# Two transformer layers on one core: the feed-forward's front inside the rope attention, the feed-forward as one block of 128-row steps

## The edit

Three of the four fronts become entries of the planner's order inside the rope attention, each in the parts "lift", "project" and "rows", after the last head group of the row groups 3, 2 and 1. Their reciprocal root is computed on VectorE by a guess from the bits and four Newton steps, where ScalarE's Sqrt stood. The front of row group 0 stays in the feed-forward. The feed-forward is one block of sixteen steps of 128 rows, in the order of row groups 3, 2, 1, 0, with two or three buffers between engines and no barrier between groups; the gated bias is added to x by GpSimd. The decay layer's normalization of row groups 3, 2 and 1 happens in that block, and the decay layer starts its first products in the same order of row groups. Its scratch tiles move into buffers that are kept across the stages. The diff, cut to its core:

```diff
--- before.py
+++ after.py
...
+ROWS_ORDER = (3, 2, 1, 0)
...
+class Feed:
...
+    def lift(self, pe, n, out):
+        g = ROWS_ORDER[n]
+        for k in range(KD):
+            for t in range(GT):
+                last = self.nc.tensor.transpose(out[k][:, t * P:(t + 1) * P],
+                                                self.attn[:, g * GT + t, k * P:(k + 1) * P], self.ident[:])
+            last.then_inc(self.sem["atr"], 1)
+
+    def take_lifted(self, v, n, out):
+        if n:
+            v.wait_ge(self.sem["y"], 2 * n)
+        for k in range(KD):
+            v.wait_ge(self.sem["atr"], KD * n + k + 1)
+            self.nc.vector.tensor_copy(self.aT[:, k, :], out[k][:]).then_inc(self.sem["aT"], 1)
+
+    def project(self, pe, n, out):
+        pe.wait_ge(self.sem["wo"], 16)
+        pe.wait_ge(self.sem["aT"], KD * (n + 1))
+        for t in range(GT):
+            for k in range(KD):
+                last = self.nc.tensor.matmul(out[t // 2][:, (t % 2) * D:(t % 2 + 1) * D],
+                                             self.aT[:, k, t * P:(t + 1) * P], self.wo[:, k, :],
+                                             start=(k == 0), stop=(k == KD - 1))
+            if t % 2:
+                last.then_inc(self.sem["y"], 1)
+
+    def add_rows(self, v, n, out):
+
+        nc, g = self.nc, ROWS_ORDER[n]
+        chain = Chain(v, self.sem["vec"], self.links)
+        if n:
+            chain.settle()
+        for i in range(GT // 2):
+            v.wait_ge(self.sem["y"], 2 * n + i + 1)
+            nc.vector.tensor_tensor(self.upd[:, 2 * i:2 * i + 2, :], out[i][:].rearrange("p (t n) -> p t n", t=2),
+                                    self.gates[:, 0, 0:1, :].to_broadcast([P, 2, D]), ALU.mult)\
+                .then_inc(self.sem["upd"], 1)
+        v.wait_ge(self.sem["upd"], 2 * n + 2)
+        chain.link(nc.vector.tensor_tensor(self.rows(g), self.rows(g), self.upd[:], ALU.add))
+        for t in range(GT):
+            chain.did(nc.vector.bn_stats(self.stats[:, t, :], self.rows(g)[:, t, :]))
+        chain.settle()
+        for t in range(GT):
+            chain.did(nc.vector.bn_aggr(self.mv[:, t, :], self.stats[:, t, :]))
+        chain.settle()
+        chain.link(nc.vector.tensor_scalar(self.root[:], self.mv[:, :, 1], LN_EPS, None, ALU.add))
+        chain.did(nc.vector.tensor_scalar(self.half[:], self.root[:], -0.5, None, ALU.mult))
+        chain.link(nc.vector.tensor_scalar(self.guess[:], self.root[:].bitcast(U32), 1, None,
+                                           ALU.logical_shift_right))
+        chain.link(nc.vector.tensor_scalar(self.rstd[:].bitcast(U32), self.guess[:], -1.0, ROOT_GUESS,
+                                           ALU.mult, ALU.add))
+        for _ in range(4):
+            chain.link(nc.vector.tensor_tensor(self.root[:], self.rstd[:], self.rstd[:], ALU.mult))
+            chain.link(nc.vector.tensor_tensor(self.root[:], self.root[:], self.half[:], ALU.mult))
+            chain.link(nc.vector.scalar_tensor_tensor(self.rstd[:], self.root[:], 1.5, self.rstd[:], ALU.add, ALU.mult))
+        if n:
+            v.wait_ge(self.sem["tr"], n)
+        for t in range(GT):
+            last = nc.vector.tensor_scalar(self.xn[:, t, :], self.rows(g)[:, t, :], self.mv[:, t, 0:1],
+                                           self.rstd[:, t:t + 1], ALU.subtract, ALU.mult)
+        last.then_inc(self.sem["xn"], 1)
+        self.links = chain.n
+
+    def turn(self, pe, n, out):
+        pe.wait_ge(self.sem["xn"], n + 1)
+        for k in range(KD):
+            for t in range(GT):
+                last = self.nc.tensor.transpose(out[k][:, t * P:(t + 1) * P], self.xn[:, t, k * P:(k + 1) * P],
+                                                self.ident[:])
+        last.then_inc(self.sem["tr"], 1)
+
+    def modulate(self, v, n, out):
+        v.wait_ge(self.sem["tr"], n + 1)
+        for k in range(KD):
+            self.nc.vector.tensor_scalar(self.hT(ROWS_ORDER[n])[:, k, :], out[k][:], self.factor[:, k:k + 1],
+                                         self.shift[:, k:k + 1], ALU.mult, ALU.add).then_inc(self.sem["mod"], 1)
...
-BANKS = {"max": 2, "shift": 1, "turn": 1}
+BANKS = {"max": 2, "shift": 1, "turn": 1, "lift": 2, "project": 2, "rows": 2}
+FRONT = ("lift", "project", "rows")
+FRONTS = 3
...
+        if self.front < FRONTS * len(FRONT):
+            s = self.steps.index((HGROUPS - 1, ROWS_ORDER[self.front // len(FRONT)]))
+            if s in self.normed:
+                out["front"] = max(self.banks[1], self.normed[s], self.front_at)
...
+                "front": 0.6}[kind]
...
+        elif kind == "front":
+            n, what = divmod(self.front, len(FRONT))
+            self.order.append((FRONT[what], n))
+            self.pe = at + (0.95, 3.6, 0.95)[what]
+            for _ in range(2):
+                self.dve = max(self.dve, self.pe + self.SEEN) + (0.65, 0.65, 0.8)[what]
+                self.bank_taken(self.dve)
+            self.dve += (0.0, 8.0, 0.0)[what]
+            self.front_at = self.dve + 0.1
+            self.front += 1
...
+                    if entry[0] == "project":
+                        feed.add_rows(v, entry[1], two_banks(at))
+                    if entry[0] == "rows":
+                        v.wait_ge(sem["vg"], HGROUPS)
+                        feed.modulate(v, entry[1], two_banks(at))
...
+                    if entry[0] in FRONT:
+                        out = [take_bank(pe, at + i) for i in range(2)]
+                        if entry[0] == "lift":
+                            pe.wait_ge(sem["norm"], steps.index((HGROUPS - 1, ROWS_ORDER[entry[1]])) + 1)
+                            feed.lift(pe, entry[1], out)
+                        elif entry[0] == "project":
+                            feed.project(pe, entry[1], out)
+                        else:
+                            feed.turn(pe, entry[1], out)
...
+        ROUTE, WTR, BASE, ROWS = bank[2], (bank[3], bank[7]), bank[4:7], bank[0:2]
+        ORDER = [g * GT + t for g in ROWS_ORDER for t in range(GT)]
+        FIRST = GROUPS - 1
...
+                def base(i):
+                    if i >= 3:
+                        pe.wait_ge(sem["res"], i - 2)
+                    if i == 0:
+                        pe.wait_ge(sem["l_wbase"], 16)
+                    t, hT = i % GT, feed.hT(ROWS_ORDER[i // GT])
+                    for k in range(KD):
+                        mm = nc.tensor.matmul(BASE[i % 3][:], hT[:, k, t * P:(t + 1) * P], wbase[:, k, :],
+                                              start=(k == 0), stop=False, skip_group_check=True)
+                    mm.then_inc(sem["base"], 1)
+
+                def turn(i):
+                    pe.wait_ge(sem["wxa"], i + 1)
+                    if i >= 2:
+                        pe.wait_ge(sem["wxaT"], i - 1)
+                    for k in range(KD):
+                        mm = nc.tensor.transpose(WTR[i % 2][:, k * P:(k + 1) * P], wxa[:, i % 2, k * P:(k + 1) * P],
+                                                 ident[:])
+                    mm.then_inc(sem["wtr"], 1)
+
+                def expand(i):
+                    if i == 0:
+                        pe.wait_ge(sem["l_wexp"], 16)
+                    pe.wait_ge(sem["wxaT"], i + 1)
+                    for k in range(KD):
+                        mm = nc.tensor.matmul(BASE[i % 3][:, 0:D], wxaT[:, i % 2, k, :], wexp[:, k, :],
+                                              start=False, stop=(k == KD - 1), skip_group_check=True)
+                    mm.then_inc(sem["done"], 1)
...
+                feed.lift(pe, FIRST, ROWS)
+                hidden(0)
+                feed.project(pe, FIRST, ROWS)
+                logits(0)
+                pe.wait_ge(sem["l_bias"], 16)
+                pe.wait_ge(sem["ones"], 1)
+                nc.tensor.matmul(WTR[0][:, 0:D], ones[:], bias[:], start=True, stop=True).then_inc(sem["bias"], 1)
+                base(0)
+                hidden(1)
+                pe.wait_ge(sem["gbias"], 1)
+                for i in range(TILES + 1):
+                    n, t = divmod(i, GT)
+                    if i < TILES:
+                        turn(i)
+                    if i + 1 < TILES:
+                        base(i + 1)
+                    if i < TILES:
+                        expand(i)
+                    if t == 0 and n + 1 < GROUPS:
+                        logits(n + 1)
+                    if t == 2 and n + 2 < GROUPS:
+                        hidden(n + 2)
+                    if i == 1:
+                        feed.turn(pe, FIRST, ROWS)
+                    if t == 3 and 0 < n < GROUPS:
+                        ahead.turn_rows(pe, n - 1, ROWS)
...
+                for n in range(GROUPS):
+                    g = ROWS_ORDER[n]
+                    if n == FIRST:
+                        gp.wait_ge(feed.sem["xn"], GROUPS)
+                    rows = feed.rows(g)
+                    nc.gpsimd.tensor_tensor(rows, rows, gbias[:].unsqueeze(1).to_broadcast([P, GT, D]),
```

(156 more changed lines are left out.)

434 lines of the change are left out of this document (216 added, 218 removed).

## What the kernel has to compute

```python
h = layernorm(x) * (1 + ca) + sa                     # layer 0
x = x + ga * rope_attention(h, wq, wk, wv, wo)       # 16 heads of 16, causal; ends in out @ wo.T
h = layernorm(x) * (1 + cb) + sb
x = x + gb * routed_ffn(h)
h = layernorm(x) * (1 + ca1) + sa1                   # layer 1
x = x + ga1 * decay_attention(h)                     # 16 heads of 128
...                                                  # layernorm, ternary feed-forward

def routed_ffn(x):
    hid = silu(x @ rw1.T + rb1)                      # 64 wide
    logits = (hid @ rw2.T + rb2)[:, :16] + gates
    topv, topi = top_k(logits, 2)
    coeff = zeros.at[rows, topi].set(softmax(topv))
    xa = einsum('ni,eri->ner', x, A)                 # 16 experts of rank 16
    return x @ W.T + bias + einsum('ner,eor->no', xa * coeff[:, :, None], B)
```

## The kernel as it stood

| | before |
|---|---|
| median of the timed runs | 1561.82 us (1552.51 to 1565.74) |
| profiled execution, own time | 1560.66 us |
| its span | 1559.0 us |
| TensorE (PE) busy | 1435.3 us, 92% |
| VectorE (DVE) busy | 956.0 us, 61% |
| ScalarE (ACT) busy | 770.6 us, 49% |
| GpSimd (POOL) busy | 419.8 us, 27% |
| mean granted clock of TensorE | 0.95 of full |

### One profiled run, no edit

The page is one execution under the profiler, slowest core; times in us unless marked ns, Lnnn a source line. Parts: engine busy times, 40 slices in busy tenths (PEclk is TensorE's granted clock), DMA queues, the critical chain, the costliest instruction groups (busy, mean ns, idle before and its releaser), DMA issues. The chain is left out here.

```text
span 1559.0 us, 27795 instructions
## 1 busy us (share of the span) xinstructions
PE 1435.3 (92%) x10514; PEld 1071.7 (69%) x10514; DVE 956.0 (61%) x1861; ACT 770.6 (49%) x1461; POOL 419.8 (27%) x374
## 2 busy tenths in 40 slices
PE   3789999999999977977999999998999999998797
PEld 1455554444444435646899899998989999998676
DVE  5787888888998315654454545353665747457453
ACT  1123557777787853315553535455343534343453
POOL 3100000101100111002351615343261625343352
PEclk8897989999999987997999999999999999999899
DMA  4153100301100010002010100101020111102000
GB/s 170 54 182 113 32 2 2 84 3 43 42 1 3 2 64 1 0 1 88 1 38 11 50 6 19 41 15 48 21 66 12 41 41 35 52 1 82 28 27 27
DMA packets 32114, 60.36 MB, mean 39 GB/s; under 512 B 6259, under 2 KB 16244, under 8 KB 29940
## 3 DMA queue, kind: packets, MB, share of 16 engines
q1 hardware_dynamic: 31988, 58.64, 11.3%
HBM read 42.63 MB, written 15.73 MB: 37 GB/s over the span
## 5 line engine op out<-in xcount | busy, mean ns | idle before, releaser
L767 DVE TENSOR_REDUCE ra_pm<-psum 128x1 f32<-128x512 f32 (+3 forms) x640 | 347.3, 605 | 52.4 <-PE psum L851 30.1
L815 ACT ACTIVATE ra_prob<-psum 128x512 f32<-128x512 f32 (+3 forms) x640 | 304.3, 533 | 103.6 <-PE psum L875 98.5
L893 PE MATMUL psum<-ra_prob,vg 128*32 128x256 f32 (+2 forms) x2176 | 174.3, 395 | 1.6 <-POOL ra_prob L746 1.1
L841 PE MATMUL psum<-kst,qst 48*128 48x512 f32 (+3 forms) x894 | 168.3, 420 | 7.1 <-DVE ra_pm L767 6.2
L94 PE MATMUL psum<-h1h,ahead_wh 128*128 128x512 f32 x384 | 163.2, 425 | 1.6 <-DVE h1l L1784 1.3
L875 PE MATMUL psum<-qst,kst 50*128 50x512 f32 (+3 forms) x640 | 158.3, 447 | 2.0 <-ACT ra_prob L815 1.5
L96 PE MATMUL psum<-h1h,ahead_wl 128*128 128x512 f32 x384 | 153.2, 399 | 0.0
L95 PE MATMUL psum<-h1l,ahead_wh 128*128 128x512 f32 x384 | 152.5, 397 | 0.0
L875 PEld LDWEIGHTS psum<-qst,kst 50*128 50x128 f32 x640 | 74.1, 189 | 90.4 <-ACT ra_prob L815 78.2
L841 PEld LDWEIGHTS psum<-kst,qst 48*128 48x128 f32 x894 | 90.2, 206 | 58.3 <-DVE ra_pm L767 40.4
L1849 DVE TENSOR_TENSOR x<-x,psum 128x512 f32<-128x512 f32 x56 | 38.2, 687 | 139.4 <-PE psum L96 139.4
(11 more groups left out here) (253 smaller groups left out, 3105.8 us busy)
## 6 DMA issues: line engine op xcount, KB each, us to landing
qk_parts<-part SPq DMA_DIRECT2D x16, 512.0 KB, 4.6
ahead_raw<-in_wpair SPq DMA_DIRECT2D x8, 1024.0 KB, 5.0
kst<-qk_parts SPq DMA_DIRECT2D x96, 64.0 KB, 2.3
qst<-qk_parts SPq DMA_DIRECT2D x96, 64.0 KB, 2.3
mod_wm<-in_wmod SPq DMA_DIRECT2D x2, 1536.0 KB, 7.9
ternary<-da_tout SPq DMA_DIRECT2D x24, 128.0 KB, 1.9
x<-in_x SPq DMA_DIRECT2D x1, 2048.0 KB, 13.8
x_saved<-x SPq DMA_DIRECT2D x4, 512.0 KB, 4.0
```

The costliest lines, as they stand in the source:

```text
L767: nc.vector.tensor_reduce(pm[:, s % 2, t, 2 * pr + hh, p:p + 1], PM[(at + hh) % MB][:, 0:w], AX.X, ALU.max).then_inc(sem["red"], 1)
L815: nc.scalar.activation(prob[:, b % NB, h, off:GN], ST[e % SB][:, off:GN], ACT.Exp, scale=float(DK) ** -0.5).then_inc(sem["exp"], 1)
L841: last = nc.tensor.matmul(out[hh][:, 0:w], qst[on, gi % 2, pr, cq * GN + t * P:cq * GN + (t + 1) * P], kst[on, gi % 2, pr, p * GN:p * GN + ...
L893: last = nc.tensor.matmul(AV[h * VW:(h + 1) * VW, on], vg[:, gi % 2, kb, h, :], prob[:, b % NB, h, on], start=(kb == 0), stop=(kb == GT * ...
```

## Forecast, written ahead of the run

TensorE was taken to set the pace at the attention's end, the feed-forward to start with an empty pipe. Decay layer's first product at 693, not 712.90, saves 20 us, plus 2 or 3 behind it: 1562 - 23 = 1539 us, range 1518 to 1557.

## Timing with the edit

Change in run time: -0.82%.

The changed kernel took 1549.59 us (median of 18 runs, 1536.33 to 1555.97) against 1558.64 us for the kernel before (18 runs, 1552.51 to 1568.7). The ratio is 0.9918, 95% interval 0.9893 to 0.9943: about 13 us, faster by 0.8%. It is the ratio of the means, 1547.09 and 1559.92 us; the medians are only 9 us apart, since the runs of neither kernel lie evenly about their mean. The profiled execution took 1540.23 us, its span is 1538.2 us.

A forecast was written before the change was run, and what follows sets the result against it.

The forecast's parts named there:

- faster by over 1%: Whole kernel: the outcome given the highest chance, 0.68, against 0.26 for within 1% and 0.06 for slower.
- The first two moved fronts: End of the rope attention: fronts 0 and 1 cost about 12 us at a full clock, as TensorE has no room.
- front 2: Third moved front: waits for the last attention step but one, ends some 13 us after the old last attention transpose.
- The block ends near 690: Feed-forward block: begins near 595, takes 80 us for four groups and about 15 for filling, so ends near 690.
- 15 us of filling: Feed-forward: filling the pipe, with the last front and first choice of experts ahead of the second tile, adds about 15.
- 20 us for each group: Feed-forward: a turn without its front is 17.8 us, taken as 20 for waits between 128-row steps, 80 for four.
- The decay layer starts 3 us later: After the feed-forward block: three row groups are already normalized, so the first product comes near 693 instead of 712.90.
- The 2 to 3 us behind it: Decay layer: 2 or 3 us more saved from what it had still to normalize behind its first product.
- The strongest way to the other side: 128-row steps chain waits at 6.5 us each, 104 for sixteen; fronts delay attention another 10: about 1573 us.

## Looking back

### Why the prediction was right, and where a term missed

The forecast was 1539 us, 23 us less than the 1562 it started from; measured were 1549.59 us and a ratio of 0.9918, some 13 us less. The direction and most of the path were right, the size was too large: likeliest was said to be faster by over 1%, and what came is 0.8%, with an interval that just reaches 1%.

The main cause of the measured outcome: three fronts (lift of the attention's rows, output projection, normalization) left the feed-forward for the attention's end, and sixteen steps of 128 rows, which no longer wait for fronts, took the place of turns with barriers. TensorE's work did not go away; what went is idle time and time at a low clock. It reads off best where the next layer is normalized at its old place, in the kernel that took 1548.92 us (0.9895). Against the kernel before, the attention's end is 13.6 us longer at a full clock (52.17 to the changed kernel's 65.75), the lead-in 8.6 us shorter (22.38 to 13.80), the feed-forward's body 17.7 (103.22 to 85.53) and the way to the next layer 3.8 (17.63 to 13.87): 16.4 us less in all. Some 5.5 of them are TensorE's busy time, since a lift and a projection that took 1.97 and 5.75 us in the old lead-in, at a clock of 0.66, take 1.09 and 3.72 under the attention. The other 11 are idle time, 5.7 in the body (11.7 to 6.0), 3.8 on the way to the next layer and 1.5 in the lead-in.

Neither half did it alone. With the normalization of the next layer at its old place in each case, the four corners measured, as ratios to the kernel before:

| | fronts in the feed-forward | three fronts under the attention |
|---|---|---|
| turns of 512 rows with barriers | 1 (the kernel before) | 1.0101 (1.004 to 1.0162) |
| one block of 128-row steps | 1.0051 (1.0008 to 1.0093) | 0.9895 (0.9855 to 0.9935) |

At a mean clock of 0.95, from a line fitted through the runs of each, they are 1561.6, 1565 (from four runs, whose mean clock was 0.941), 1568.9 and 1549.5 us: the upper right corner is 4 us above the kernel before rather than 16. Both single halves also carry something of their own, so the table shows that neither gained as it was built, not that neither could. The steps with fronts in them waited 27.9 us for normalized rows in one placing of the fronts. The turns without fronts waited 9.8 us for a load in the lead-in, and their one turn with a front took 30.4 us where such a turn took 25.4 before.

Step by step:

- The first two moved fronts cost about 12 us in the attention, since TensorE is full there, and 13 us later, with the third (front 2) done, the feed-forward's block begins near 595: right in the sum, 594.47. At the same granted clock of 1.00 the attention's end took 65.75 us with fronts and 52.17 without, but these 13.6 us also hold the lift and the projection of front 2. The rest is 8.2 us from the last attention transpose to the end of front 2's own (6.30 of them waiting for VectorE's normalized rows) and 2.7 to the block's first lift.
- The block ends near 690, after 15 us of filling and 20 us for each group: right in the sum, 689.76, by two misses that cancel. From the block's first lift to the first step it took 22.3 us, 7 more than forecast, and the steps 73.0, 18.2 a group, 7 less.
- The decay layer starts 3 us later: it took 5.69 us, so the first product came at 695.45 and not at 693. The 2 to 3 us behind it came as said: 842.75 against 846.1 us.
- The term that missed is in none of these places but in how far one execution stands for many. On the pair of traces the kernel won 20.8 us, near the 23 forecast; the means of 18 runs each give 12.8. The trace of the changed kernel was 6.9 us quicker than the mean of its runs (1540.23 against 1547.09), that of the kernel before 0.7 us longer (1560.66 against 1559.92), so most of the traces' agreement with the forecast beyond 13 us is luck. Time goes with the mean granted clock, 10.3 us for 0.01, and the forecast added stage times of one execution and had no term for the clock. The changed kernel's runs did not have a lower clock than those of the kernel before (0.951 on the mean of 18, and 0.948 of 32).
- A candidate for the missing microseconds is the price of the fronts under the attention. The forecast took it at a full clock. Of three traces with the fronts there, the attention's end had a clock of 1.00, 0.88 and 0.86 and took 65.75, 72.38 and 73.96 us; of four without, it had 1.00, 1.00, 0.97 and 0.91. Against the 52.17 us without fronts at a full clock, 72.38 is 20 us more and not 14. Seven traces do not show that the fronts lower the clock, so this stays open.
- The forecast also counted the early normalization as most of the gain at the decay layer's start, about 14 of 17.6 us. With that part undone the kernel was as fast (0.9895 against 0.9918, with overlapping intervals). The way to the first product went from 5.69 back to 13.87 us only: TensorE waited 7.4 us there for the first normalized rows where it waited 11.15 before, since steps of 128 rows leave VectorE one tile to add at the end and a turn four. And the feed-forward's body shrank from 92.12 to 85.53 us. Most of the gain there was given back in the body.
- That fronts could be moved for their lead-in alone was not enough of a reason. Put into the block of steps, they made the kernel some 20 us slower. Their work only moved back (12 us less in the attention's end, 15 more in the body), and 17 us of waits came on top. With the next layer's normalization at its old place as well, TensorE waited 27.9 us in four pieces for normalized fronts, because VectorE needs about 8 us of chained operations for one and takes no tile between them. In the trace of the changed kernel they run from 581.40 to 589.66 us.
- In the turns of the kernel before, TensorE had its own work during that chain: it waited for the next normalized rows for 0.8 us in all:

```profile
PE psum L143 <- DVE ff_xn L131: 0.8, 2, 0.4
```

- The strongest way to the other side, steps of 6.5 us, did not come: 73.0 us for sixteen steps are 4.6 each.

### What to carry to other kernels

Work moved from one busy stretch of an engine to another gains nothing by itself; what can be gained is the idle time and the low clock of the place it leaves, and what waits for it where it goes. Here that took both halves, the fronts under the attention and steps that run through without barriers. Price a move by both places: the 14 us in the attention bought, with the steps, 19 in lead-in and body against the kernel before, and 41 where the steps are there in both (140.8 us against 99.3), while the early normalization moved 8 us from one stage and paid 7 in the other. And with a clock that changes from run to run, compare many timed runs; two traces were off by 8 us in their difference. Compare traces from a common event on: the kernel without three fronts was 22.8 us shorter than the changed one, but 7.5 us of that lay ahead of the stretches in which the two differ.

### What was not expected of the hardware

The granted clock fell in stretches in which TensorE was nearly always busy, and at other places in other executions. Here are the stretches 125 to 250 us and 500 to 575 us, for the changed kernel and for the one with the next layer's normalization at its old place, which do the same up to there:

```profile
125.00:250.00 125.00, 119.93 (x1074) 65.44 (x1074) 104.19 (x199) 64.86 (x135) 9.72 (x22) 0.86 0.12 35
500.00:575.00 75.00, 71.57 (x668) 36.47 (x665) 44.86 (x117) 53.38 (x116) 9.80 (x18) 1.00 0.01 2
```

```profile
125.00:250.00 125.00, 118.98 (x1150) 63.33 (x1152) 109.62 (x210) 71.03 (x147) 9.77 (x22) 0.95 0.14 36
500.00:575.00 75.00, 71.95 (x593) 36.51 (x590) 38.18 (x104) 47.69 (x105) 9.08 (x17) 0.89 0.01 2
```

The first reached the same transpose of the attention 7.6 us later than the other (517.10 against 509.50), the other then took 6.6 us more to the last one (72.38 against 65.75); at their last attention transpose they are 1 us apart. Each clock is a mean of pieces at the two levels, 1.2 and 2.4 GHz. The second kernel had 1.00 from 509.5 to 540 us and 0.53 from 540 to 545, mostly at the lower level, behind 5 us in which TensorE was busy for 4.42; the changed kernel stayed at 1.00 through the same work (4.47 of 5 us busy). The Trainium skill (TensorE: Matmul & The Clock Gate, section "What's actually happening") says that the gate's ratio is set by how busy the engine has been. Neither that pair of busy times nor those of the whole stretch, 71.57 and 71.95 of 75 us, tells the two kernels apart; no run here shows what does.

Some small VectorE operations grew while GpSimd ran a long operation. In the changed kernel GpSimd ran three additions in one piece from 608.52 on, 6.95 us, and in that time VectorE's operations on 4, 8 and 128 elements took 1.25, 2.32 and 2.38 us; the same ones for the next group, from 629.98 on, took 0.15, 0.17 and 0.29. Other operations in that time did not grow: the search for the largest values took 0.41 us at 608.60 and at 628.95. The lines:

```profile
608.52 6.95 POOL L1250 TENSOR_TENSOR x<-x,ff_gbias 128x1024 f32<-128x1024 f32 x3 [29.77 <-DVE ff_gbias L1331]
```

```profile
610.88 2.32 DVE L1285 CAST ff_topf<-ff_topi 128x8 f32<-128x8 uint32 x1
613.24 2.38 DVE L1288 TENSOR_TENSOR ff_pick<-ff_iota,ff_topf 128x128 f32<-128x128 f32 x1
...
630.12 0.17 DVE L1285 CAST ff_topf<-ff_topi 128x8 f32<-128x8 uint32 x1
630.32 0.29 DVE L1288 TENSOR_TENSOR ff_pick<-ff_iota,ff_topf 128x128 f32<-128x128 f32 x1
```

That is some 5 us in the chain of the first choice of experts, ahead of the first step, where TensorE then waited 3.66 us. By the Trainium skill (SBUF — State Buffer, section "SBUF: two separate sides") VectorE and GpSimd share a pair of ports that one of them holds for a whole instruction; the trace agrees in that the two longer ones each took about as long as one GpSimd addition (6.95 / 3 = 2.3 us), and the three end at 610.89, 613.20 and 615.62, where by the same estimate the additions end (610.84, 613.15, 615.47). The kernel before has it too: an operation on 4 elements took 4.38 us from 603.15 on, beside one of GpSimd of 4.51 us from 603.00 on, and TensorE then waited 5.08 us. What starting the bias additions later would bring was not tried.
